# A graph layer with a dense 10000x10000 matrix on one core: loops unrolled, seven raw buffers instead of four, three hi and three lo instead of four, PSUM sets in turn, epilogue spread over the steps

## The chip, the core and the metric

The kernel runs on one core of a Trainium2 chip. The metric is the device time of one execution in microseconds (us); lower is better. TensorE (PE) multiplies into PSUM; VectorE (DVE), ScalarE (ACT) and GpSimd (POOL) do elementwise work; SyncE (SP) issues most of the DMAs. Each engine runs its own program in order, and semaphores tie the programs together.

## The reference

With N = 10000 users and as many items, HID = 128, everything in fp32:

```
h   = item_feat @ W_item.T + b_item            # [items, 128]
b   = x @ W_user.T + b_user                    # [users, 128]
y   = x + relu(adj @ h + b)                    # adj: [users, items], dense in memory, 400 MB
out = (y - mean(y)) / sqrt(var(y) + 1e-5)      # over the 128 columns
```

## The kernel before

The host hands over `adj` transposed and cut into five groups of 2000 users, so that one row of a group is 2000 contiguous fp32 numbers (8000 bytes). On the core the result stands transposed: 128 hidden columns on the partitions, 2000 users of a group along four PSUM banks of 512, 512, 512 and 464 columns.

A **step** takes one tile of 128 items (128 rows x 2000 users, 1000 KB). To keep fp32 accuracy with the matmul type fp32r, each fp32 operand is split into a rounded part `hi` and a rest `lo`, and three products are added: hi·h_hi, hi·h_lo and lo·h_hi. One step is therefore

- a load `raw <- adj_T` issued by SP (L171, L198);
- a rounding copy `hi <- raw` on ACT (`round_tile`, L268);
- a subtraction `lo <- raw - hi` on DVE (`subtract_step`, L387);
- 12 matmuls on PE (`multiply_step`, L563): four banks hi·h_hi, four hi·h_lo, four lo·h_hi. The lo product comes last, so `lo` may be later than `hi`.

A group has 80 steps: 78 full tiles, one step for the product of x with W_user ("x step"), and a "tail" step of 32 items in which three products are stacked on 96 partitions (4 matmuls); the last tile has 112 rows. 80 steps are 20 blocks of `SLOTS = 4`, and `raw`, `hi` and `lo` have four buffers each, indexed by the position in the block. SP waits for `lo_ready` of the step four earlier before it loads into a `raw` slot; ACT waits for `step_done` of the step four earlier (the whole step) before it writes a `hi` slot.

In group 0 the kernel also makes h: PE multiplies batches of four item tiles (`multiply_h`, L558, 8 matmul records a batch), DVE adds the bias, ACT rounds, DVE subtracts, woven into the blocks. The items come through `stage` in chunks of 16 tiles.

The **epilogue** of a group (relu on ACT, `y = x + relu` on POOL, L257, 16 transposes on PE, statistics on DVE, the scale, the normalising on ACT, the store by SP) is woven into fixed blocks of the next group's steps; after the last group it runs by itself. One PSUM set (`acc`) takes the sums, the other (`aux`) takes h and the transposes. So the first step of the next group waits, bank by bank, for the relu of the last group:

```
for n in range(BANKS):
    if g is not FIRST_GROUP:
        pe.wait_ge(relu_done, g * BANKS + (n - BANKS + 1))
    multiply(n, 0, h_hi[:, 0, :], hi, start=True)
```

Group 0 is written out on PE; groups 1 to 4 are one loop body on each engine (`pe.Fori(1, GROUPS)`), with inner loops over blocks on SP, ACT and DVE. The order is written by hand; no scheduler moves anything.

Of the kernel before, what the change touches and what calls it, by code (L numbers as in the profile page):

```python
# [1 line left out]

# [11 lines left out]
EPS = 1e-5  # L33

GROUPS = 5
GROUP_USERS = USERS // GROUPS
# [3 lines left out]
WIDTH = [min(BANK, GROUP_USERS - n * BANK) for n in range(BANKS)]  # L40

TAIL = 32
TAIL_ROWS = 3 * TAIL
TILES = -(-(ITEMS - TAIL) // P)
SHORT = ITEMS - TAIL - (TILES - 1) * P
H_TILES = TILES + 1

STEPS = TILES + 2
COUNTED = STEPS - 1
SLOTS = 4  # L50
BLOCKS = STEPS // SLOTS
GROUP_START = 0
FIRST_GROUP = 0
FIRST_BATCH = 0
SPECIAL = BLOCKS - 2
TAIL_SLOT, X_SLOT = 1, 2
TAIL_STEP, X_STEP = SPECIAL * SLOTS + TAIL_SLOT, SPECIAL * SLOTS + X_SLOT
LAST_SLOT, LAST_STEP = SLOTS - 1, STEPS - 1
assert STEPS % SLOTS == 0
# [3 lines left out]
LAST_BATCH = H_TILES - (H_BATCHES - 1) * BATCH  # L63
CHUNK = 4 * BATCH
CHUNKS = -(-H_TILES // CHUNK)

# [4 lines left out]
HALF_BANKS = BANKS // 2  # L71
HALF_SUBS = SUBS // 2


STATS_BLOCKS = (2, 3)
MERGE_BLOCKS = (4, 5)
RSTD_BLOCKS = (6, 7)
NORM_BLOCKS = (8, 9)
WOVEN = 10
STORE_BLOCK = 11  # L80


def build(nc, adj_T, x_T, item_T, w_item_T, w_user_T, b_item, b_user, out):
    ctx = ExitStack()
    with ctx:
# [5 lines left out]

        raw = sb("raw", [P, SLOTS, GROUP_USERS])
        hi = sb("hi", [P, SLOTS, GROUP_USERS], F32R)
        lo = sb("lo", [P, SLOTS, GROUP_USERS], F32R)
        h_hi = sb("h_hi", [P, H_TILES + 1, HID], F32R)
        h_lo = sb("h_lo", [P, H_TILES + 1, HID], F32R)
        h_tail = sb("h_tail", [TAIL_ROWS, HID], F32R)
        h_sum = sb("h_sum", [P, BATCH * HID])
        res = sb("res", [P, GROUP_USERS])
        stage = sb("stage", [P, 2, CHUNK * P])  # L100
        relu = stage[:, 0, 0:GROUP_USERS]
        norm = stage[:, 1, 0:SUBS * HID].rearrange("p (s c) -> p s c", c=HID)
# [55 lines left out]
        def banks():  # L158
            return [(n, slice(n * BANK, n * BANK + WIDTH[n])) for n in range(BANKS)]


        @block.sync
        def _(sp):
            def load_items(c, skip=0):
                first, end = c * CHUNK + skip, min((c + 1) * CHUNK, H_TILES)
                sp.dma_start(stage[:, c % 2, skip * P:(end - c * CHUNK) * P],
                             item_T[:, first * P:end * P]).then_inc(item_loaded[c % 2], 16)

            def load(g, b, j):
                row = g * ITEMS + b * (SLOTS * P) + j * P  # L170
                sp.dma_start(raw[:, j, :], adj_T[bass.ds(row, P), 0:GROUP_USERS]).then_inc(raw_loaded[j], 16)  # L171

            def load_start(g):

                for j in range(SLOTS - 1):
                    sp.wait_ge(lo_ready, g * COUNTED + (j - SLOTS + 2))
                    load(g, GROUP_START, j)
                sp.wait_ge(last_lo_ready, g * BANKS)
                load(g, GROUP_START, SLOTS - 1)

            def load_block(g, b):
                for j in range(SLOTS):
                    sp.wait_ge(lo_ready, g * COUNTED + b * SLOTS + (j - SLOTS + 1))
                    load(g, b, j)

            def load_last_blocks(g):
                for k in range(SPECIAL * SLOTS, STEPS):
                    j = k % SLOTS
                    sp.wait_ge(lo_ready, g * COUNTED + (k - SLOTS + 1))
                    if k == X_STEP:  # L190
                        source, rows = x_T[bass.ds(g * P, P), 0:GROUP_USERS], P
                    elif k == TAIL_STEP:
                        source, rows = adj_T[bass.ds(g * ITEMS + (ITEMS - TAIL), TAIL), 0:GROUP_USERS], TAIL
                    else:
                        rows = SHORT if k == LAST_STEP else P
                        first = (k if k < TAIL_STEP else k - 2) * P
                        source = adj_T[bass.ds(g * ITEMS + first, rows), 0:GROUP_USERS]
                    sp.dma_start(raw[0:rows, j, :], source).then_inc(raw_loaded[j], 16)  # L198

            def store(e, first, end):  # L200

                whole = min(end, SUBS - 1)
                rows = out[bass.ds(e * GROUP_USERS + first * P, (whole - first) * P), :]
                sp.dma_start(rows.rearrange("(s p) c -> p s c", p=P), norm[:, first:whole, :]  # L204
                             ).then_inc(out_stored, 16)
                if whole < end:
                    sp.dma_start(out[bass.ds(e * GROUP_USERS + whole * P, SUB_USERS[whole]), :],  # L207
                                 norm[0:SUB_USERS[whole], whole, :]).then_inc(out_stored, 16)


            sp.dma_start(stage[:, 0, 0:BATCH * P], item_T[:, 0:BATCH * P]).then_inc(item_first_loaded, 16)
            load(FIRST_GROUP, 0, 0)
            load_items(0, skip=BATCH)
            for j in range(1, SLOTS):
                load(FIRST_GROUP, 0, j)
            load_items(1)
            for c in range(2, CHUNKS):
                with sp.Fori(1 if c == 2 else 4 * (c - 2), 4 * (c - 1)) as b:
                    load_block(0, b)
                sp.wait_ge(h_psum_done, 4 * (c - 1))  # L220
                load_items(c)
            with sp.Fori(4 * (CHUNKS - 2), SPECIAL) as b:
                load_block(0, b)
            load_last_blocks(0)

            with sp.Fori(1, GROUPS) as g:
                load_start(g)
                with sp.Fori(1, STORE_BLOCK) as b:
                    load_block(g, b)
                sp.wait_ge(normed, g * 2)  # L230
                store(g - 1, 0, SUBS)
                with sp.Fori(STORE_BLOCK, SPECIAL) as b:
                    load_block(g, b)
                load_last_blocks(g)

            e = GROUPS - 1
            for half in range(2):
                sp.wait_ge(normed, e * 2 + half + 1)
                if half == 1:
                    sp.wait_ge(normed_too, 1)  # L240
                store(e, half * HALF_SUBS, (half + 1) * HALF_SUBS)
            sp.wait_ge(out_stored, 32 * e + 16 * 3)


        @block.gpsimd
        def _(pool):
            pool.dma_start(b_item_all[:, :], b_item.partition_broadcast(P)).then_inc(biases_loaded, 16)
            pool.dma_start(b_user_col[:, :], b_user).then_inc(biases_loaded, 16)
# [4 lines left out]

            def add_residual(e, of_banks):
                for n, cols in of_banks:
                    pool.wait_ge(relu_done, e * BANKS + n + 1)
                    pool.tensor_tensor(res[:, cols], relu[:, cols], res[:, cols], ALU.add).then_inc(y_ready, 1)  # L257

            with pool.Fori(1, GROUPS) as g:
                add_residual(g - 1, banks())  # L260
            add_residual(GROUPS - 1, (banks()[0], banks()[-1]))


        @block.scalar
        def _(act):
            def round_tile(g, b, j, rows=P):
                act.wait_ge(raw_loaded[j], g * (16 * BLOCKS) + b * 16 + 16)
                act.activation(hi[0:rows, j, :], raw[0:rows, j, :], ACT.Copy).then_inc(hi_ready, 1)  # L268

            def round_step(g, b, j, rows=P):  # L270

                act.wait_ge(step_done, g * COUNTED + b * SLOTS + (j - SLOTS + 1))
                round_tile(g, b, j, rows)

            def round_special_block(g, between=lambda: None):
                round_step(g, SPECIAL, 0)
                round_step(g, SPECIAL, TAIL_SLOT, rows=TAIL)
                between()

                act.wait_ge(raw_loaded[X_SLOT], g * (16 * BLOCKS) + 16 * (SPECIAL + 1))  # L280
                act.activation(res[:, :], raw[:, X_SLOT, :], ACT.Copy)
# [67 lines left out]
            with act.Fori(1, GROUPS) as g:  # L349
                e = g - 1  # L350

                for j in range(LAST_SLOT):
                    act.wait_ge(step_done, g * COUNTED + (j - SLOTS + 2))
                    round_tile(g, GROUP_START, j)
                    if j == 0:
                        relus(e)
# [326 lines left out]
```

## Time and profile before

| | us |
|---|---|
| time, median of 3 runs | 1183.98 |
| the runs | 1181.93, 1183.98, 1191.46 |
| profiled execution, first to last instruction (span) | 1175.1 |
| PE busy, share of the span | 1125.3, 96% |
| DVE busy | 959.1, 82% |
| ACT busy | 811.5, 69% |
| bytes moved by DMA | 416.40 MB |

Of the profiled execution the page tells the span alone; the median of the runs is 8.9 us above it, and that difference is taken as what lies around the span. The page gives busy times and a chain of waits; the trace behind it is asked for single stretches. A busy PE is a PE with modelled matmul ends, so its 96% is read together with the waits.

### The profile page before, as it was taken

What the parts mean: (1) busy time and instruction counts of PE and PEld (TensorE: products, weight loads), DVE (VectorE), ACT (ScalarE), POOL (GpSimd) and SP (SyncE); (2) the same over time, 40 slices, a digit from 0 to 9 for tenths busy, and PEclk for the clock granted to TensorE, in tenths of its full rate; (3) what the DMA queues carried; (4) which work ended last, traced back from release to release, by engine and by line L of the source; (5) the groups of instructions that cost most, each with busy time, mean ns of one, the idle gap of its engine ahead of it and who ended that gap; (6) DMA issues with size and microseconds to landing.
All of it is one profiled execution on the core that took longest, in us unless ns stands there. A gap on an engine that the chain in (4) does not pass through costs nothing.

```text
span 1175.1 us, 14913 instructions
## 1 busy us (share of the span) xinstructions
PE 1125.3 (96%) x4998; PEld 920.2 (78%) x4998; DVE 959.1 (82%) x689; ACT 811.5 (69%) x551; POOL 35.1 (3%) x26
## 2 busy tenths in 40 slices
PE   6999999999999999999999999999999799999995
PEld 5888888878877778788778878888777688887784
DVE  5898888978877789887778889888687888877796
ACT  5676666766786677766857786677666766766684
POOL 0000000010000000200000011000000300000000
PEclk9999999999999999999999999999999999999998
DMA  9999999889999999999999999999999999999993
GB/s 358 403 380 394 355 373 345 325 318 361 377 347 349 362 382 362 359 349 353 345 370 380 389 361 338 357 360 359 372 362 346 354 353 354 350 352 373 365 368 114
DMA packets 68481, 416.40 MB, mean 354 GB/s; under 512 B 6752, under 2 KB 17008, under 8 KB 68048
## 3 DMA queue, kind: packets, MB, share of 16 engines
q1 hardware_dynamic: 68080, 415.44, 93.2%
q8 instruction: 44, 0.72, 0.2%
q0 software_dynamic: 64, 0.07, 0.1%
q10 hardware_dynamic: 288, 0.13, 0.0%
q14 instruction: 5, 0.04, 0.0%
HBM read 410.49 MB, written 5.12 MB: 354 GB/s over the span
## 4 chain that ended last, share of the span: by engine, by line
DMA 34%; PE 31%; DVE 15%; ACT 12%; issue 5%; SPq 3%; ACTq 0%; POOL 0%; DVEq 0%; POOLq 0%
DMA raw<-adj_T 33%; PE acc L563 30%; DVE lo L387 13%; ACT hi L268 10%; SPq L207 2%; PE aux L558 1%; ACT stage L316 1%; DVE hi L396 1%; DMA b_user_col<-b_user 1%; SPq L171 1%; DVE stats L431 0%; DVE hi L395 0%; SPq L204 0%; ACT stage L302 0%; DVE res L469 0%
## 5 line engine op out<-in xcount | busy, mean ns | idle before, releaser
L387 DVE TENSOR_TENSOR lo<-raw,hi 128x2000 fp32r<-128x2000 f32 x390 | 876.3, 2257 | 194.5 <-ACT hi L268 191.8
L268 ACT ACTIVATE hi<-raw 128x2000 fp32r<-128x2000 f32 (+1 forms) x395 | 738.7, 1878 | 329.8 <-DMA raw<-adj_T 280.6
L563 PE MATMUL acc<-hi,h_hi 128*128 128x512 f32 (+1 forms) x1580 | 432.0, 392 | 19.7 <-issue 9.1
L563 PE MATMUL acc<-lo,h_hi 128*128 128x512 f32 (+1 forms) x1580 | 431.0, 391 | 5.8 <-DVE lo L387 5.6
L563 PE MATMUL acc<-hi,h_lo 128*128 128x512 f32 (+1 forms) x1580 | 428.2, 389 | 0.0
L563 PEld LDWEIGHTS acc<-hi,h_hi 128*128 128x128 f32 x1580 | 294.5, 189 | 86.7 <-ACT hi L268 15.8
L563 PEld LDWEIGHTS acc<-lo,h_hi 128*128 128x128 f32 x1580 | 295.1, 188 | 77.1 <-DVE lo L387 17.9
L563 PEld LDWEIGHTS acc<-hi,h_lo 128*128 128x128 f32 x1580 | 297.4, 188 | 61.5
L257 POOL TENSOR_TENSOR res<-stage,res 128x512 f32<-128x512 f32 (+1 forms) x18 | 33.2, 1880 | 1125.8 <-ACT stage L302 1125.8
L558 PE MATMUL aux<-w_item,stage 128*128 128x128 f32 x158 | 23.5, 298 | 8.8 <-DMA w_user<-w_user_T 5.8
L558 PEld LDWEIGHTS aux<-w_item,stage 128*128 128x128 f32 x158 | 22.8, 212 | 10.2 <-DMA w_user<-w_user_T 5.8
L316 ACT ACTIVATE stage<-aux,shift,rstd 128x128 f32<-128x128 f32 x76 | 27.5, 471 | 2.6 <-DVE shift L462 2.6
L302 ACT ACTIVATE stage<-acc,b_user_col 128x512 f32<-128x512 f32 (+1 forms) x20 | 13.3, 678 | 7.4 <-PE acc L563 7.2
L431 DVE BATCH_NORM_STATS2 stats<-aux 128x6 f32<-128x128 f32 x80 | 16.8, 280 | 0.0
L291 ACT ACTIVATE hi<-raw 112x512 fp32r<-112x512 f32 (+1 forms) x20 | 10.8, 610 | 5.2 <-DMA raw<-adj_T 5.2
L423 DVE TENSOR_TENSOR h_lo<-h_sum,h_hi 128x512 f32 (+2 forms) x20 | 13.6, 678 | 0.7 <-ACT h_hi L296 0.7
L415 DVE TENSOR_TENSOR h_sum<-aux,b_item_all 128x512 f32<-128x512 f32 (+1 forms) x20 | 13.5, 677 | 0.5 <-PE aux L558 0.5
L296 ACT ACTIVATE h_hi<-h_sum 128x512 f32 (+2 forms) x20 | 12.1, 607 | 1.0 <-DVE h_sum L415 1.0
L407 DVE TENSOR_TENSOR lo<-raw,hi 112x512 fp32r<-112x512 f32 (+1 forms) x20 | 12.2, 672 | 0.0
L396 DVE TENSOR_TENSOR hi<-raw,hi 32x2000 fp32r<-32x2000 f32 x5 | 11.2, 2231 | 0.1
L616 PE MATMUL aux<-ident,res 128*128 128x128 f32 x80 | 10.1, 275 | 0.5 <-POOL res L257 0.4
L616 PEld LDWEIGHTS aux<-ident,res 128*128 128x128 f32 x80 | 8.8, 139 | 1.9 <-POOL res L257 1.1
(29 smaller groups left out, 52.2 us busy)
## 6 DMA issues: line engine op xcount, KB each, us to landing
raw<-adj_T SPq DMA_DIRECT2D x385, 1000.0 KB, 6.9
raw<-x_T SPq DMA_DIRECT2D x5, 1000.0 KB, 4.8
raw<-adj_T SPq DMA_DIRECT2D x5, 875.0 KB, 5.9
out<-stage SPq DMA_DIRECT2D x4, 960.0 KB, 8.2
stage<-item_T SPq DMA_DIRECT2D x3, 1024.0 KB, 8.7
raw<-adj_T SPq DMA_DIRECT2D x5, 250.0 KB, 4.5
stage<-item_T SPq DMA_DIRECT2D x1, 960.0 KB, 8.8
stage<-item_T SPq DMA_DIRECT2D x1, 768.0 KB, 9.1
```

What stands on the lines that cost most here:

```text
L207: sp.dma_start(out[bass.ds(e * GROUP_USERS + whole * P, SUB_USERS[whole]), :], norm[0:SUB_USERS[whole], whole, :]).then_inc(out_stored, 16)
L257: pool.tensor_tensor(res[:, cols], relu[:, cols], res[:, cols], ALU.add).then_inc(y_ready, 1)
L268: act.activation(hi[0:rows, j, :], raw[0:rows, j, :], ACT.Copy).then_inc(hi_ready, 1)
L316: done = act.activation(norm[0:users, s, :], aux[0:users, n, col:col + HID], ACT.Identity, bias=shift[0:users, s:s + 1], scale=rstd[0:user ...
L387: dve.tensor_tensor(lo[0:rows, j, :], raw[0:rows, j, :], hi[0:rows, j, :].bitcast(F32), ALU.subtract).then_inc(lo_ready, 1)
L396: dve.tensor_tensor(hi[TAIL:2 * TAIL, TAIL_SLOT, :], raw[0:TAIL, TAIL_SLOT, :], rounded, ALU.subtract).then_inc(lo_ready, 1)
L415: dve.tensor_tensor(h_sum[:, 0:tiles * HID].rearrange("p (t c) -> p t c", c=HID), aux[:, bank, 0:tiles * HID].rearrange("p (t c) -> p t c" ...
L423: dve.tensor_tensor(h_lo[part].rearrange("p t c -> p (t c)"), h_sum[:, 0:tiles * HID], h_hi[part].rearrange("p t c -> p (t c)").bitcast(F3 ...
L431: done = dve.bn_stats(stats[0:users, s, :], aux[0:users, n, col:col + HID])
L558: done = pe.matmul(aux[:, q % 2, (t % BATCH) * HID:(t % BATCH + 1) * HID], stage[:, chunk % 2, at:at + P], w_item[:, :], start=True, stop= ...
L563: return pe.matmul(acc[:, n, 0:WIDTH[n]], weights, moving[0:rows, j, n * BANK:n * BANK + WIDTH[n]], start=start, stop=stop)
L616: done = pe.transpose(aux[0:users, n, col:col + HID], res[:, s * P:s * P + users], ident[:, :])
```

## The change

All loops are gone: every engine's program is a straight list made from one table of steps. The numbers of buffers part: 7 `raw`, 3 `hi`, 3 `lo`. A `hi` slot is free after the eighth matmul of its step (`hi_used`), a `lo` slot after the twelfth (`lo_used`), a `raw` slot after the subtraction of the step (`lo_ready`), seven loads earlier. The two PSUM sets take the groups in turn, and a group is transposed in its own set. x goes into `res` by its own DMA and no longer through `raw` and a copy; in group 0 its product is the first step, elsewhere step 40. The sum `y = x + relu` moves from POOL to DVE (but for one bank of the last group). Each piece of the epilogue has its own step. In the last group the last three tiles are laid out by bank on the host (`adj_last`), so that bank 0 is finished three quarters of that work earlier than bank 3.

```diff
-SLOTS = 4
+RAW, HI, LO = 7, 3, 3
+RELU_AT = 3
+ADD_AT = 4
+TRANSPOSE_AT = 6
+STATS_AT = 10
+MERGE_AT = 15
+ROOT_AT = 20
+SCALE_AT = 24
+NORM_AT = 33
+X_LOAD_AT = 22
+STORE_AT = 54
...
+        order.insert(0 if g == 0 else 40, ("x", W_TILE))
+        if g == LAST:
+            order += [("bank", n) for n in range(BANKS)]
...
+        sets = [ctx.enter_context(nc.psum_tensor(name, [P, BANKS, BANK], F32)) for name in ("even", "odd")]
+        h_psum = sets[1]
...
+            def load(st):
+                j = st.raw % RAW
+                if st.raw >= RAW:
+                    sp.wait_ge(lo_ready, RAW_STEPS[st.raw - RAW].s)
...
+            sp.dma_start(w_item[:, :], w_item_T).then_inc(w_item_loaded, 16)
+            for half in range(2):
+                cols = slice(half * 2 * BANK, min((half + 1) * 2 * BANK, GROUP_USERS))
+                sp.dma_start(res[:, cols], x_T[0:P, cols]).then_inc(x_half_loaded[half], 16)
             load_items(0, skip=BATCH)
+            for st in STEPS:
+                if st.g == 0 and st.kind != "x":
+                    if st.tile == 2:
+                        load_items(1)
...
+                if st.g > 0 and st.k == X_LOAD_AT:
+                    sp.wait_ge(transposed, st.g * BANKS)
+                    sp.dma_start(res[:, :], x_T[st.g * P:(st.g + 1) * P, 0:GROUP_USERS]).then_inc(x_loaded, 16)
+                if st.g > 0 and st.k == STORE_AT:
+                    sp.wait_ge(normed, st.g)
+                    store(st.g - 1, 0, SUBS)
+                if st.kind != "x":
+                    load(st)
...
+            def round_step(st):
+                j = st.s % HI
+                if st.s > HI:
+                    act.wait_ge(lo_ready, st.s - HI)
+                if st.s >= HI:
+                    act.wait_ge(hi_used, st.s - HI + 1)
...
+                if st.kind == "tail":
+                    act.activation(hi[2 * TAIL:3 * TAIL, j, :], rounded, ACT.Copy)
+                act.activation(hi[0:st.rows, j, 0:st.width], rounded, ACT.Copy).then_inc(hi_ready, 1)
...
+                pe.wait_ge(hi_ready, st.s)
                 for n in range(BANKS):
+                    multiply(st.g, n, h_hi[rows, tile, :], hi[rows, j, COLS[n]], start=st.k == 0)
                 for n in range(BANKS):
+                    done = multiply(st.g, n, h_lo[rows, tile, :], hi[rows, j, COLS[n]])
+                done.then_inc(hi_used, 1)
+                pe.wait_ge(lo_ready, st.s)
+                for n in range(BANKS):
+                    done = multiply(st.g, n, h_hi[rows, tile, :], lo[rows, of_lo, COLS[n]], stop=last)
+                done.then_inc(lo_used, 1)
...
+            by_bank = GROUP_STEPS[LAST][-BANKS:]
+            multiply_bank(by_bank[0])
+            multiply_bank(by_bank[1])
+            multiply_bank(by_bank[2], between=turn_first)
```

How the rows of the programs move is seen at three places. First SP, which issues the loads: here its loop over the blocks of a later group before (`raw` is the load buffer, `lo_ready` counts DVE's subtractions).

```order
L228 UNCONDITIONAL_BRANCH
L228 ISA
L171 ISA [waits lo_ready]
L171 DMA raw<-adj_T 128x2000
L183 REGISTER_ALU
L171 ISA [waits lo_ready]
L171 DMA raw<-adj_T 128x2000
```

And the same engine now, in one later group (`res` takes x, `stage` holds the rows to be stored):

```order
L217 DMA raw<-adj_T 128x2000 [waits lo_ready] x27
L244 DMA res<-x_T 128x2000 [waits transposed]
L217 DMA raw<-adj_T 128x2000 [waits lo_ready] x31
L222 DMA out<-stage 128x15x128 [waits normed]
L226 DMA out<-stage 80x128
L217 DMA raw<-adj_T 128x2000 [waits lo_ready] x19
```

The register work and the branches are gone, and x and the store stand in the one queue ahead of 53 and 22 later loads of the group.

Second PE at the end of a group, before (`acc` takes the sums of every group):

```order
L563 MATMUL acc<-hi,h_hi 128x464 [waits last_lo_ready]
L563 MATMUL acc<-hi,h_lo 128x464
L563 MATMUL acc<-lo,h_hi 128x464
L639 UNCONDITIONAL_BRANCH
L639 ISA
L571 ISA [waits lo_ready]
L563 MATMUL acc<-hi,h_hi 128x512 [waits relu_done]
L563 MATMUL acc<-hi,h_lo 128x512
```

And now, between the same two groups (`even` and `odd` are the two PSUM sets):

```order
L527 MATMUL even<-lo,h_hi 128x512 [waits lo_ready]
L527 MATMUL even<-lo,h_hi 128x512 x2
L527 MATMUL even<-lo,h_hi 128x464
L527 MATMUL odd<-hi,h_hi 128x512 [waits hi_ready,h_sum_ready]
L527 MATMUL odd<-hi,h_hi 128x512 x2
L527 MATMUL odd<-hi,h_hi 128x464
L527 MATMUL odd<-hi,h_lo 128x512 x3
```

The branch and the wait for the relu are gone; the next group begins in the other set.

Third DVE in the first 15 steps of a later group, now (`res` is x and then y, `stats` the statistics). Before, the sums stood on POOL, and the statistics of two banks at a time stood ahead of steps 8 and 12.

```order
L409 TENSOR_TENSOR res<-stage,res 128x464 [waits relu_done]
L386 TENSOR_TENSOR lo<-raw,hi 128x2000 [waits hi_ready,lo_used] x3
L413 BN_STATS stats<-even 128x6 [waits transposed]
L413 BN_STATS stats<-even 128x6 x3
L386 TENSOR_TENSOR lo<-raw,hi 128x2000 [waits hi_ready,lo_used]
L413 BN_STATS stats<-even 128x6 [waits transposed]
L413 BN_STATS stats<-even 128x6 x3
L386 TENSOR_TENSOR lo<-raw,hi 128x2000 [waits hi_ready,lo_used]
```

One bank's sum now follows each of steps 4 to 7, and one bank's statistics each of steps 10 to 13.

## Rows read from the trace of the kernel before

**Rows 1.** The page: span, and all that DMA moved.
```profile
span 1175.1 us, 14913 instructions
...
DMA packets 68481, 416.40 MB, mean 354 GB/s; under 512 B 6752, under 2 KB 17008, under 8 KB 68048
```

**Rows 2.** Waits, whole span: who waited for whom, total us, times, longest.
```profile
ACT hi L268 <- DMA raw<-adj_T: 280.6, 284, 3.8
...
PEld acc L563 <- issue: 11.8, 4, 4.5
```

**Rows 3.** Waits of SP's queue, whole span, same columns.
```profile
SPq L171 <- DVE lo L387: 766.9, 342, 11.4
```

**Rows 4.** Chain that ended last, in order: start us, us, what, how many.
```profile
27.96 10.87 PE acc L563 x48
39.73 10.87 PE acc L563 x48
...
950.04 67.97 PE acc L563 x300
```

**Rows 5.** Timeline at a group's end: start us, us, engine, line, op [idle before].
```profile
474.29 0.37 PE L563 MATMUL acc<-lo,h_hi 112*128 112x464 f32 x1
...
477.33 0.49 PE L563 MATMUL acc<-hi,h_hi 128*128 128x512 f32 x1 [2.68 <-issue]
...
488.31 1.91 PE L616 MATMUL aux<-ident,res 128*128 128x128 f32 x16
```

**Rows 6.** Windows: busy us (count) of each engine, PEclk, DMA share, GB/s.
```profile
0.00:15.00 15.00, 5.86 (x24) 5.27 (x24) 3.69 (x7) 5.42 (x5) 1.93 (x8) 1.00 0.82 296
...
10.00:20.00 10.00, 7.80 (x34) 6.89 (x35) 8.60 (x8) 8.47 (x7) 0.00 (x0) 1.00 1.01 426
16.00:246.00 230.00, 230.00 (x1084) 193.29 (x1085) 200.53 (x121) 161.19 (x106) 0.50 (x1) 1.00 0.97 373
350.00:425.00 75.00, 71.67 (x305) 55.99 (x304) 55.95 (x26) 46.86 (x26) 0.00 (x0) 1.00 0.96 359
```

**Rows 7.** Timeline at the start: the first matmuls for h, the first step.
```profile
5.84 2.08 PE L558 MATMUL aux<-w_item,stage 128*128 128x128 f32 x8 [5.84 <-DMA w_user<-w_user_T]
...
15.98 0.47 PE L563 MATMUL acc<-hi,h_hi 128*128 128x512 f32 x1 [1.33 <-DVE lo L387]
```

**Rows 8.** Instructions on tile raw: ns min/median/max, first and last start us.
```profile
L268 ACT ACTIVATE hi<-raw x395: 1848/1878/1914, 11.7 to 1150.2; 128x2000 fp32r<-128x2000 f32 x196, 32x2000 fp32r<-32x2000 f32 x2
L387 DVE TENSOR_TENSOR lo<-raw,hi x390: 2208/2242/3373, 13.6 to 1152.1; 128x2000 fp32r<-128x2000 f32 x195
```

**Rows 9.** Page, groups of instructions: line, engine, op | busy us, mean ns.
```profile
L431 DVE BATCH_NORM_STATS2 stats<-aux 128x6 f32<-128x128 f32 x80 | 16.8, 280 | 0.0
...
L407 DVE TENSOR_TENSOR lo<-raw,hi 112x512 fp32r<-112x512 f32 (+1 forms) x20 | 12.2, 672 | 0.0
...
L439 DVE BATCH_NORM_AGGREGATE moments<-stats 128x2 f32<-128x6 f32 x80 | 6.4, 153 | 0.0
```

**Rows 10.** Page, DMA issues: count, KB each, median us to landing.
```profile
raw<-adj_T SPq DMA_DIRECT2D x385, 1000.0 KB, 6.9
...
out<-stage SPq DMA_DIRECT2D x4, 960.0 KB, 8.2
```

**Rows 11.** Timeline at the end: tail step, last landing, last matmul, last sum, last store.
```profile
1142.49 1.18 PE L563 MATMUL acc<-hi,h_tail 96*128 96x512 f32 x4 [0.32 <-DVE hi L396]
...
1153.06 2.15 ACT L291 ACTIVATE hi<-raw 112x512 fp32r<-112x512 f32 x4 [0.97 <-DMA raw<-adj_T]
...
1159.63 0.37 PE L563 MATMUL acc<-lo,h_hi 112*128 112x464 f32 x1
...
1160.76 1.51 POOL L257 TENSOR_TENSOR res<-stage,res 128x464 f32<-128x464 f32 x1 [0.69 <-ACT stage L302]
...
1171.36 0.62 SPq L207 DMA_DIRECT2D out<-stage  x1
```

**Rows 12.** DMA queues in 16 to 246 us: packets, MB, share.
```profile
q8 instruction: 9, 0.15, 0.2%
```

More of the change, by code:

```diff
@@ L20 @@
 from contextlib import ExitStack
+from dataclasses import dataclass
 import numpy as np
@@ L69, with items_of, all_steps, build @@
 SUBS_PER_BANK = BANK // P
[L71 to L83, printed above, removed]
+def items_of(tile):
+    if tile == TAIL_TILE:
+        return ITEMS - TAIL, TAIL
+    if tile == SHORT_TILE:
+        return FULL * P, SHORT
+    return (tile if tile < TAIL_TILE else tile - 2) * P, P
+@dataclass
+class Step:
+    g: int
+    k: int
+    s: int
+    kind: str
+    tile: int
+    rows: int
+    width: int
+    raw: int
+    lo: int
+def all_steps():
+    steps, raws, los = [], 0, 0
+    for g in range(GROUPS):
+        tiles = list(range(H_TILES if g < LAST else FIRST_BANK_TILE))
+        order = [("tail" if t == TAIL_TILE else "tile", t) for t in tiles]
+        order.insert(0 if g == 0 else 40, ("x", W_TILE))
+        if g == LAST:
+            order += [("bank", n) for n in range(BANKS)]
+        for k, (kind, t) in enumerate(order):
+            rows = P if kind in ("x", "bank") else items_of(t)[1]
+            width = BANK_TILES * WIDTH[t] if kind == "bank" else GROUP_USERS
+            steps.append(Step(g, k, len(steps), kind, t, rows, width,
+                              -1 if kind == "x" else raws, -1 if kind == "tail" else los))
+            raws += kind != "x"
+            los += kind != "tail"
+    return steps
+STEPS = all_steps()
+GROUP_STEPS = [[st for st in STEPS if st.g == g] for g in range(GROUPS)]
+RAW_STEPS = [st for st in STEPS if st.raw >= 0]
+LO_STEPS = [st for st in STEPS if st.lo >= 0]
+LO_UNTIL = [sum(st.g <= g for st in LO_STEPS) for g in range(GROUPS)]
+RELU_AT = 3
[8 more added lines that the diff above has]
+STORE_AT = 54
+def build(nc, adj_T, adj_last, x_T, item_T, w_item_T, w_user_T, b_item, b_user, out):
     ctx = ExitStack()
@@ L173, in load_start @@
[L173 to L198, printed above, removed]
@@ L200, in store @@
             def store(e, first, end):
                 whole = min(end, SUBS - 1)
-                rows = out[bass.ds(e * GROUP_USERS + first * P, (whole - first) * P), :]
+                rows = out[e * GROUP_USERS + first * P:e * GROUP_USERS + whole * P, :]
                 sp.dma_start(rows.rearrange("(s p) c -> p s c", p=P), norm[:, first:whole, :]
@@ L222, in _ @@
[L222 to L234, printed above, removed]
@@ L252, in _ @@
                                base=0, pattern=[[-1, P]], channel_multiplier=1).then_inc(ident_ready, 1)
[L254 to L261, printed above, removed]
+            pool.wait_ge(relu_done, LAST * BANKS + 3)
@@ L264, in _ @@
+            pool.tensor_tensor(res[:, COLS[2]], relu[:, COLS[2]], res[:, COLS[2]], ALU.add).then_inc(y_too_ready, 1)
         @block.scalar
         def _(act):
[L266 to L273, printed above, removed]
@@ new lines, in take_relu, with take_root, normalise @@
+            def take_relu(e, n):
+                act.activation(relu[:, COLS[n]], sets[e % 2][:, n, 0:WIDTH[n]], ACT.Relu,
+                               bias=b_user_col[:, 0:1]).then_inc(relu_done, 1)
+            def take_root(nth, first, end):
+                act.wait_ge(merged, nth)
+                act.activation(std[:, first:end], moments[:, first:end, 1], ACT.Sqrt, bias=eps_col[:, 0:1]
+                               ).then_inc(std_ready, 1)
+            def normalise(e, first, end):
+                for s in range(first, end):
+                    users = SUB_USERS[s]
+                    done = act.activation(norm[0:users, s, :], turned(e, s), ACT.Identity,
+                                          bias=shift[0:users, s:s + 1], scale=rstd[0:users, s:s + 1])
+                return done
@@ new lines, in _ @@
+            dve.tensor_tensor(res[:, COLS[3]], relu[:, COLS[3]], res[:, COLS[3]], ALU.add).then_inc(y_ready, 1)
+            for part in range(6):
+                make_scale(LAST + 1, 0, 2 * SUBS_PER_BANK, part)
+            for half in range(2):
+                dve.wait_ge(transposed, LAST * BANKS + 4 + half)
+                first = 3 * SUBS_PER_BANK + half * SUBS_PER_BANK // 2
+                take_stats(LAST, first, first + SUBS_PER_BANK // 2)
+            dve.wait_ge(stats_taken, LAST * BANKS + 5)
@@ new lines, in _ @@
+            merge_stats(2 * SUBS_PER_BANK, SUBS)
+            for part in range(6):
+                make_scale(LAST + 2, 2 * SUBS_PER_BANK, SUBS, part)
+            dve.wait_ge(shift_ready, LAST + 2)
+            for s in range(SUBS - SUBS_PER_BANK // 2, SUBS):
+                users = SUB_USERS[s]
+                done = dve.tensor_scalar(norm[0:users, s, :], turned(LAST, s), rstd[0:users, s:s + 1],
+                                         shift[0:users, s:s + 1], ALU.mult, ALU.add)
+            done.then_inc(normed_too, 1)
@@ L620, in _, with transpose, transpose_bank @@
+            def transpose(e, first, end):
+                for s in range(first, end):
+                    done = pe.transpose(turned(e, s), res[:, s * P:s * P + SUB_USERS[s]], ident[:, :])
+                done.then_inc(transposed, 1)
+            def transpose_bank(e, n):
+                transpose(e, n * SUBS_PER_BANK, (n + 1) * SUBS_PER_BANK)
+            pe.wait_ge(w_item_loaded, 16)
             pe.wait_ge(ident_ready, 2)
             multiply_h(0)
+            pe.wait_ge(w_lo_ready, 1)
@@ L622, in _ @@
+            multiply_first()
             multiply_h(1)
[L623 to L634 removed]
```

627 lines of the change are left out of this document (293 added, 334 removed).

## The prediction, made before the change was run

> **What bounds the kernel now.** The page first: a span of 1175.1 us and 416.40 MB [rows 1]. Then the price of a step on PE, from the chain of waits. Its longest unbroken run of PE is 300 matmuls, 25 steps, in 67.97 us, so a step costs 2.72 us when PE waits for nothing [rows 4]. In group 0 four steps and one batch of h start 11.77 us after the four before (27.96 to 39.73); less four steps of 2.72 a batch of h costs 0.89.
>
> From these prices the whole of PE's work follows. The first step starts at 16.0 [rows 7]. 395 steps at 2.72 are 1074.4 us; the 17 batches of h behind that moment 15.1; five tail steps at 1.18 [rows 11] 5.9; four times 16 transposes at 1.9 [rows 5] 7.6. That ends at 1119.0. The last matmul ended at 1159.63 + 0.37 = 1160.0 [rows 11]. So **PE lost 41 us between its first and its last step**, and another 15.1 us pass behind its last matmul.
>
> Where were the 41 lost? In group 0, PE was busy for all of 230 us [rows 6], so it is in groups 1 to 4. ACT waited 280.6 us for landings, in 284 waits [rows 2], and SP waited 766.9 us for DVE to give back a raw slot [rows 3]: the next load is often issued too late. A load takes 6.9 us from issue to landing [rows 10]; of four slots one is being rounded and one subtracted, so about two loads are under way, 5.4 us of PE's work. From 350 to 425 us PE was busy for 71.67 of 75 us while DMA moved 359 GB/s [rows 6]. PE asks for 1.024 MB in 2.72 us, 376 GB/s. A smaller part is the end of a group: PE then sat 2.68 us on "issue" [rows 5], that is, on no semaphore, where its loop branches back; such waits of its weight loads make 11.8 us in 4 cases [rows 2].
>
> **Can DMA give more than 376?** The window that tells is 10 to 20 us, where SP had put seven loads in the queue without waiting: 426 GB/s at a DMA share of 1.01 [rows 6], while PE, ACT and DVE were at work. The Trainium skill, "DMA: Bandwidth & Descriptors", section Bandwidth, says that transfers between HBM and SBUF are bound by HBM at about 358 GB/s per core; that speaks against this change. By that rule 416.40 MB would take 1163 us, an estimate from the page. These 10 us are above it, so I go by the window.
>
> **The change, part by part.**
>
> *Seven raw slots.* Five loads may now be under way instead of two: 13.6 us of PE's work against 6.9 us to land. At 426 GB/s all bytes need 977 us, well below PE's work. So the loads stop setting the pace, and the landing waits of ACT no longer reach PE. A store takes 8.2 us [rows 10] in the same queue, and x 2.4; 13.6 covers either. SP's own new waits (transposes at step 22, normalised rows at step 54) stand about seven steps ahead of PE but behind work of steps 6 to 9 and 33 to 40: no cost.
>
> *No branch, sets in turn.* The gaps at group ends go. The branch is not there, and the first step writes a set that is free. Both are in the 41.
>
> *Three hi and three lo.* PE frees hi of step s-3 at 1.81 us into that step (8 of 12 matmuls). Rounding takes 1.88 and subtracting 2.24 [rows 8], with two hand-overs of about 0.2, so hi of step s is there at 3.9 and lo at 6.3. PE wants them at 8.2 and 10.0. **DVE may thus fall 3.7 us behind before PE waits.** No cost in plain steps.
>
> *Epilogue on DVE.* A plain subtraction leaves 2.72 - 2.24 = 0.48 of slack, perhaps 0.3 with hand-overs. Steps 4 to 7 add a sum of 0.67 (sized like a 512-column subtraction), steps 10 to 13 four statistics of 0.28 each, step 15 sixteen merges of 0.153 [rows 9]. DVE falls behind by 4 x 0.2 to 0.4, then 4 x 0.6 to 0.8, then 2.0 to 2.2, and wins back 0.9 to 1.4 in steps 8, 9 and 14. It ends 3.8 to 6.1 behind, against 3.7: PE waits 0 to 2.4 in each of four groups, 0 to 10 in all; nearest to small, since the means of rows 9 are longer than the spacing inside a run. I take 3.5.
>
> *Tail step.* ACT now copies twice (1.88 each) where DVE did a shorter copy. Its stack is ready at 1.81 + 3.76 + 2.24 + 0.4 = 8.2, when PE wants it: 0 to 1 us, five times. I take 2.5.
>
> *Start.* The x step comes first, behind 1 MB of x. Then PE wants the third batch of h, whose items stand behind two raw tiles: w and bias 0.2, x 1.0, items 0.5, tiles 2.0, items 0.5, together 4.3 MB. Before, 296 GB/s on average had brought 4.4 MB by 15.0 us [rows 6]. With 0.5 for the hand-over and 0.9 to 2.1 for the batch (8 matmuls took 2.08 at the start [rows 7]) the second step starts at 16.1 to 17.1; I take 16.5. If the queue ran at 426 from the start it would be 13. So a step is won and 0.5 lost again.
>
> *By bank at the end.* The matmuls are the same, with 8 transposes (1.0) between them. Behind the last matmul stand relu, sum, 4 transposes, statistics, scale, normalising and a store, as before. The sum of the last bank takes 0.67 on DVE for 1.51 on POOL [rows 11], so 15.1 becomes 14.2. It could be 11, if the fewer statistics behind the end count in full, and 16.5, if the second root queues on ACT behind eight normalisings.
>
> **Sum.** 16.5 + 394 x 2.72 (1071.7) + 15.1 + 5.9 + 7.6 + 1.0 = 1117.8; with 6 of waits 1123.8; with 14.2 a span of 1138. Against the profiled span that is 37 less. The median of the runs stands 8.9 above that span, so the time is **1147 us**, 3.1% below the median of 1183.98.
>
> **Rivals.**
>
> *Level (DMA and PE in step).* 359 GB/s came at a share of 0.96 [rows 6]; if full queues bring only 359 / 0.96 = 374, the bytes need 1113 us, and two stages of nearly the same length wait for each other in turn. For: group 0 moved 373 at a share of 0.97. Against: there PE itself set the pace, busy for 230 of 230 us, and asked for no more. Half of the 41 stays: 1147 + 20 - 6 = 1161.
>
> *Cap (more slots do not fill the queue).* If 359 is all that the memory gives over long stretches, 416.40 MB take 1160 us. The last load landed at 1153.1 of 1175.1, so 22 us follow: a span of 1182, a time of 1191, 0.6% above now. The change would then not do what it says. For: stretches of 75 us at that rate with PE waiting. Against: 426 for 10 us and 373 for 230. The rule of the page on DMA named above is this rival; with its 358 in place of 359 the time would be 1194, an estimate, and the 10 us at 426 do not agree with it.
>
> *Instruction fetch (slower).* PE's program is now straight for all five groups. In 230 us of group 0, 9 blocks of instructions were fetched [rows 12], for all engines; over 1120 us that is some 44. If, behind a deeper queue of loads, each came as late as the code did at a loop's end (2.68 us), PE would lose 118 us: 1265. It decides from 14 late blocks on, where the 37 are eaten. Against: PE ran group 0 from straight code without a gap, also from 16 to 20 us with the queue full.
>
> **Chances.** Forecast 0.72, level 0.12, cap 0.10, fetch 0.06. The forecast's own range: start 13 to 17.5, waits 0 to 15, end 11 to 16.5 give spans of 1125 to 1150, times of 1134 to 1159. With the level case the range is 1134 to 1168, which leaves out cap, fetch and the edges, not over 2 in 10. This kernel tells 1% from no change (1172 to 1196 counts as same): forecast and level, less a little for a level case above 1172, give 0.83 for faster, 0.11 for same, 0.06 for slower.
>
> **What the next profile would show.** PE without gaps at the four group ends (no "issue" waits above 1 us), and steps of 2.72 almost throughout. ACT waiting for PE's `hi_used` instead of landings: the 280.6 should fall below 100. DMA at 365 to 370 GB/s over the span at a share no higher than now, since PE asks for no more. A last matmul near 1124 and 14 us behind it. DVE's lag would show as PE waiting for `lo` in steps 10 to 18 of a group, and there alone. I am wrong if ACT still waits over 200 us for landings with PE waiting behind it (level or cap), if PE waits on "issue" inside a group (fetch), or if the second step starts after 20 us.

## The result and the profile after

| | before | after |
|---|---|---|
| time, median of 4 runs, us | 1182.95 | **1131.66** |
| the runs | 1177.21 to 1191.46 | 1131.37 to 1133.09 |
| span of the profiled execution | 1175.1 | 1129.1 |

The ratio is 0.9561, 95% interval 0.9503 to 0.9619. The forecast was 1147 (1134 to 1168): the direction was right, the forecast time was 15 us too long, and the measured one lies 2.3 us below the range. The page of the changed kernel (the groups' columns: busy us, mean ns, idle before and its releaser):

```profile
span 1129.1 us, 12525 instructions
PE 1108.8 (98%) x4998; PEld 921.3 (82%) x4998; DVE 951.6 (84%) x664; ACT 813.6 (72%) x538; POOL 2.0 (0%) x7
DMA packets 69737, 416.43 MB, mean 369 GB/s; under 512 B 6992, under 2 KB 17376, under 8 KB 69680
q8 instruction: 39, 0.64, 0.2%
...
q14 instruction: 18, 0.15, 0.0%
...
PE 98%; DMA 1%; ACT 0%; DVE 0%; SPq 0%; issue 0%; ACTq 0%
raw<-adj_T SPq DMA_DIRECT2D x382, 1000.0 KB, 6.7
```

Nearly the same bytes as in [rows 1] (416.43 MB for 416.40), and a chain of waits that is PE for 98%. The waits over the whole span (who for whom, total us, times, longest) are to be read beside [rows 2]:

```profile
ACT hi L286 <- PE even L527: 160.3, 171, 1.7
...
ACT hi L286 <- PE odd L527: 107.6, 124, 1.3
...
ACT hi L286 <- DMA raw<-adj_T: 10.6, 12, 1.9
```

ACT now waits for PE to give back a `hi` slot. Waits for landings took 280.6 us of ACT's time before and take 10.6 now. From 16 to 1107 us (busy us and count of PE, PEld, DVE, ACT, POOL, then PEclk, DMA share, GB/s) PE has no gap at all:

```profile
16.00:1107.00 1091.00, 1091.00 (x4917) 906.76 (x4918) 931.70 (x603) 795.15 (x509) 0.00 (x0) 1.00 0.97 376
```

The 376 GB/s are what PE asks for. The start and the end, from the timeline (start, us, engine, line, op [idle before]):

```profile
15.97 1.16 PE L522 MATMUL odd<-w_item,stage 128*128 128x128 f32 x8 [2.12 <-DMA stage<-item_T]
16.89 1.16 PE L527 MATMUL even<-hi,h_hi 128*128 128x512 f32 x4
...
1115.85 0.79 PE L527 MATMUL even<-lo,h_hi 128*128 128x464 f32 x3
...
1119.77 2.91 ACT L313 ACTIVATE stage<-even,shift,rstd 128x128 f32<-128x128 f32 x8 [2.44 <-DVE shift L444]
...
1122.53 0.34 ACT L307 ACTIVATE std<-moments,eps_col 128x8 f32<-128x8 f32 x1
```

The second step starts at 16.89, the last matmul of a sum ends at 1116.64, and 12.5 us follow.

### The profile page after: what moved, and what is told of

It is laid out like the page before. It is cut to its first block, busy times and chain, and to the rows that moved or that the text cites. A ratio compares the mean times of both kernels' runs of the same rounds, so it can differ in the third digit from the quotient of the medians.

```text
span 1129.1 us, 12525 instructions
## 1 busy us (share of the span) xinstructions
PE 1108.8 (98%) x4998; PEld 921.3 (82%) x4998; DVE 951.6 (84%) x664; ACT 813.6 (72%) x538; POOL 2.0 (0%) x7
## 2 busy tenths in 40 slices
DMA packets 69737, 416.43 MB, mean 369 GB/s; under 512 B 6992, under 2 KB 17376, under 8 KB 69680
## 4 chain that ended last, share of the span: by engine, by line
PE 98%; DMA 1%; ACT 0%; DVE 0%; SPq 0%; issue 0%; ACTq 0%
PE even L527 57%; PE odd L527 38%; PE odd L522 1%; DMA stage<-item_T 1%; PE even L577 0%; ACT stage L313 0%; PE odd L577 0%; SPq L217 0%; DVE stats L413 0%; SPq L232 0%; DVE res L492 0%; SPq L205 0%; SPq L229 0%; DVE check L436 0%; DVE rstd L440 0%
## 5 line engine op out<-in xcount | busy, mean ns | idle before, releaser
L286 ACT ACTIVATE hi<-raw 128x2000 fp32r<-128x2000 f32 (+2 forms) x396 | 741.8, 1876 | 295.2 <-PE even L527 160.3
L527 PE MATMUL even<-hi,h_hi 128*128 128x512 f32 (+1 forms) x948 | 258.1, 392 | 0.0
L527 PE MATMUL even<-hi,h_lo 128*128 128x512 f32 (+1 forms) x948 | 256.1, 390 | 0.0
L527 PE MATMUL even<-lo,h_hi 128*128 128x512 f32 (+1 forms) x948 | 253.5, 389 | 0.0
L527 PEld LDWEIGHTS even<-hi,h_lo 128*128 128x128 f32 x948 | 178.6, 188 | 36.7
L527 PEld LDWEIGHTS even<-lo,h_hi 128*128 128x128 f32 x948 | 178.1, 188 | 36.6
L527 PEld LDWEIGHTS even<-hi,h_hi 128*128 128x128 f32 x948 | 176.8, 189 | 35.1
L527 PE MATMUL odd<-hi,h_hi 128*128 128x512 f32 (+1 forms) x632 | 169.7, 390 | 0.0
L527 PE MATMUL odd<-lo,h_hi 128*128 128x512 f32 (+1 forms) x632 | 169.0, 389 | 0.0
L527 PE MATMUL odd<-hi,h_lo 128*128 128x512 f32 (+1 forms) x632 | 168.8, 388 | 0.0
L386 DVE TENSOR_TENSOR hi<-raw,hi 32x2000 fp32r<-32x2000 f32 x5 | 11.2, 2232 | 11.0 <-ACT hi L286 11.0
L394 DVE TENSOR_TENSOR h_sum<-odd,b_item_all 128x512 f32<-128x512 f32 (+1 forms) x20 | 13.6, 678 | 2.9 <-PE odd L522 2.9
L403 DVE TENSOR_TENSOR h_lo<-h_sum,h_hi 128x512 fp32r<-128x512 f32 (+1 forms) x20 | 13.6, 678 | 0.0
```

Source lines behind the costliest of these rows:

```text
L286: act.activation(hi[0:st.rows, j, 0:st.width], rounded, ACT.Copy).then_inc(hi_ready, 1)
L386: dve.tensor_tensor(to, raw[rows, of_raw, cols], hi[rows, j, cols].bitcast(F32), ALU.subtract).then_inc(lo_ready, 1)
L394: dve.tensor_tensor(h_sum[:, 0:tiles * HID].rearrange("p (t c) -> p t c", c=HID), h_psum[:, q % 2, 0:tiles * HID].rearrange("p (t c) -> p ...
L403: dve.tensor_tensor(h_lo[part].rearrange("p t c -> p (t c)"), h_sum[:, 0:tiles * HID], h_hi[part].rearrange("p t c -> p (t c)").bitcast(F3 ...
L527: return pe.matmul(sets[g % 2][:, n, 0:WIDTH[n]], weights, moving, start=start, stop=stop)
```

## The experiments

**Which part of the change is it?** Theory: a `raw` slot is held for landing + rounding + subtraction, and the number of slots has to cover that in steps of PE. Rivals: the loops, the buffers of `hi` and `lo`, the new order (sets in turn, x first, the epilogue spread). Four kernels were run in one series (the kernel before there: 1186.38, 1178.79 to 1195.67):

```diff
 # raw4
-RAW, HI, LO = 7, 3, 3
+RAW, HI, LO = 4, 3, 3
 # raw4_hl4:  4, 4, 4        raw5:  5, 3, 3
 # before_unrolled (the kernel before; the same for every loop of every engine)
...
-            with act.Fori(1, GROUPS) as g:
+            for g in range(1, GROUPS):
...
```

> The changed kernel with 4 raw slots instead of 7, all else as changed. Slots theory (late loads were most of the 41 us that PE lost): about 30 us come back, 1155 to 1168. Order theory (branches, the relu wait and POOL beside DVE were most of it; the slots hardly matter): at most 5 us come back, 1131 to 1137.

> The changed order with the old buffering, 4 raw, 4 hi, 4 lo. Slots theory: as with 4 raw and 3 hi, since PE frees hi and lo early enough, 1153 to 1168. Order theory: 1129 to 1137. If it is well below the run with 4 raw and 3 hi, the third hi and lo slot was the narrow place there and not raw.

> The changed kernel with 5 raw slots. Three loads may be under way, 8.2 us of PE's work against 6.7 us to land. Slots theory: most of the loss is already gone, 1133 to 1148. Order theory: 1131 to 1135.

> The kernel before with every loop written out, its buffers and its order kept: no branch, no register work. Slots theory: only the waits on issue at the group ends go, 10 to 15 us, 1166 to 1174. Order theory, if the loops were the main thing: 1135 to 1150. Should it be no faster than before, the branch was hidden behind the wait for the relu.

| kernel | time, us | ratio to before | landing, median us |
|---|---|---|---|
| raw4 | 1171.22 | 0.9862 (0.9820 to 0.9904) | 6.8 |
| raw4_hl4 | 1162.54 | 0.9810 (0.9744 to 0.9875) | 6.9 |
| raw5 | 1132.57 | 0.9562 (0.9525 to 0.9599) | 6.3 |
| before_unrolled | 1185.67 | 0.9986 (0.9957 to 1.0015) | 6.9 |

The fifth slot is worth 39 us against raw4 and 30 against raw4_hl4; the sixth and seventh are worth nothing that these runs show. Three of the four missed their ranges: raw4 lies 3 above that of the slots theory, raw5 0.4 below it, and before_unrolled 12 above. raw5 lies in the range of the order theory too; it is raw4 that speaks against that theory. Waits, first raw4, then raw4_hl4, then before_unrolled:

```profile
ACT hi L286 <- DMA raw<-adj_T: 239.2, 236, 5.2
DVE lo L386 <- ACT hi L286: 184.2, 259, 4.9
```

```profile
ACT hi L286 <- DMA raw<-adj_T: 284.8, 294, 4.2
```

```profile
ACT hi L268 <- DMA raw<-adj_T: 271.1, 266, 3.9
DVE lo L387 <- ACT hi L268: 194.4, 261, 3.5
```

Unrolling did shorten the group's end. At the end of group 1 PE's gap is a wait of 0.76 for DVE's `lo`, where [rows 5] had 2.68 on "issue":

```profile
478.78 0.50 PE L563 MATMUL acc<-hi,h_hi 128*128 128x512 f32 x1 [0.76 <-DVE lo L387]
```

The total didn't move, so the loops were not the cause. With four raw slots, three `hi` and `lo` instead of four cost 8.7 us, though the intervals of raw4 and raw4_hl4 overlap: ACT waits 90 us for PE instead of 28, and it is likely, but not shown, that the raw slot is given back later for it.

The order is a part of the gain. raw4_hl4 has the old four of every buffer and only the new order, and it is 24 us below the kernel before. Which part of the order does this was not tried, and ACT's waits for landings (284.8 us for 280.6) don't show it.

**Does the fifth slot do it alone?** The kernel before, unrolled, with five `raw` and, for the room, three `lo`; epilogue, sets and order are untouched:

```diff
+RAW, LO = 5, 3
-        raw = sb("raw", [P, SLOTS, GROUP_USERS])
+        raw = sb("raw", [P, RAW, GROUP_USERS])
...
+                at = g * STEPS + b * SLOTS + j
+                act.wait_ge(raw_loaded[at % RAW], 16 * (at // RAW + 1))
```

> The kernel before with its loops written out, five load buffers in place of four and, for the room, three lo in place of four (DVE then waits for PE's step three earlier); the epilogue in blocks, one PSUM set for the sums, x through raw and the sum on POOL all stay. Theory A (the number of load buffers alone sets the pace: one buffer's round is landing 6.9 + rounding 1.88 + subtraction 2.24 = 11.0 us, which four steps of PE, 10.9, do not cover and five, 13.6, do): the landing waits of ACT fall from 271 us below 40, PE loses 3 to 8 us in its steps instead of 41, a span of 1135 to 1145, a time of 1137 to 1147. Theory B (sets in turn and the spread epilogue are needed as well): over 1155, with PE waiting at the group ends.

It took 1142.81 (1141.42 to 1144.50), ratio 0.9641 (0.9597 to 0.9686). Waits:

```profile
ACT hi L255 <- PE acc L563: 225.8, 259, 3.6
...
ACT hi L255 <- DMA raw<-adj_T: 47.4, 58, 3.8
```

Theory A holds: the time is in its range and 43 us below before_unrolled, with 47 us of landing waits for the 40 expected. So the fifth slot is enough for most of the gain without the new order. It takes away a part of what the order takes away with four slots: by themselves they give 43 and 24 us, together 54 (raw5). What the other parts add to the fifth slot is 11 us of span (1140.2 against 1129.1), and the trace says where. One window of a later group, then the chain at the start and the last matmul, then the chain at the start of the changed kernel:

```profile
454.00:672.00 218.00, 216.66 (x965) 179.38 (x964) 184.63 (x129) 158.68 (x107) 5.00 (x4) 1.00 0.96 376
```

```profile
16.18 12.40 PE acc L563 x48
28.58 0.89 PE aux L558 x8
29.47 10.87 PE acc L563 x48
```

```profile
1124.74 0.37 PE L563 MATMUL acc<-lo,h_hi 112*128 112x464 f32 x1
```

```profile
28.90 10.88 PE even L527 x48
```

In before_raw5 PE lost 1.3 us in each of four groups (5.3), which sets in turn and the spread epilogue take away together (they weren't tried apart). Its fifth step starts at 29.47, where the changed kernel starts its sixth at 28.90: 3.3 us from the start, where the x step now comes first. Behind its last matmul lie 15.1 us against 12.5: 2.6. Together this is 11.2.

**Fewer still, and the limit of DMA.** In the stream kernels a full tile's third product and subtraction cover only bank 0; the rest of them is left out. raw3, stream7 and stream4 are one run each.

```diff
 # raw3:  RAW, HI, LO = 3, 3, 3
 # stream7; stream4 the same with RAW = 4
-                rows, cols, of_raw = slice(0, st.rows), slice(0, st.width), st.raw % RAW
+                rows, cols, of_raw = slice(0, st.rows), slice(0, BANK if st.kind == "tile" else st.width), st.raw % RAW
...
-                for n in range(BANKS):
+                for n in range(1):
                     done = multiply(st.g, n, h_hi[rows, tile, :], lo[rows, of_lo, COLS[n]], stop=last)
```

> The changed kernel with three load buffers. Theory (a buffer's round, landing + rounding 1.88 + subtraction 2.24 + 0.1 of hand-overs, shared by the buffers, sets a step's time as soon as it is above 2.72): with a landing of 6.3 to 6.8 a step takes 3.5 to 3.7 us and the span is 1400 to 1480. Should loads land faster because fewer are under way (4.5 us), 2.9 a step and 1180. Rival (three loads already reach what the memory gives, as four do): as with four, 1160 to 1180.

> The changed kernel with the third product and the subtraction of full tiles left to one bank of four (a part of the computation is left out): PE then has 9 matmuls a step, some 2.04 us, and asks for 502 GB/s. What DMA moves is then its own limit with seven buffers. Theory A (426 GB/s, as at 10 to 20 us in the kernel before, is sustained): a span of 980 to 1010. Level: 374 GB/s at a full share, 1113 + 22, a span of 1125 to 1140, as long as now. Cap: 359 GB/s, 1160 + 22.

> As the run with nine matmuls a step and the subtraction on one bank (the rest of the third product is left out), with four load buffers in place of seven. There DMA moved 410 to 414 GB/s, 2.49 us a step. Theory (the round of a buffer decides, and it is 1.5 us shorter here: landing 6.8 + 1.88 + 0.70 + 0.1 = 9.5, a quarter of it 2.37): four buffers are enough, a span of 1035 to 1060. Rival (four loads cannot fill the queue, whatever the round): 370 GB/s as with four buffers in the full kernel, 1120 to 1150.

raw3 took 1303.63 with a median landing of 4.8: a slot's round, shared by three, is (4.8 + 1.88 + 2.24 + 0.1) / 3 = 3.0 a step. Its window:

```profile
16.00:1107.00 1091.00, 1018.10 (x4280) 776.24 (x4281) 812.00 (x542) 684.01 (x436) 0.00 (x0) 0.99 0.89 326
```

That is 4280 matmuls where the changed kernel did 4917, so a step took 2.72 x 4917 / 4280 = 3.1. The rule holds, but a landing isn't a constant. It fell to 4.8 where fewer loads were under way, and it was 14.1 in stream7, where seven slots kept the queue full. So the step could not be worked out beforehand, and the span of 1301 lies between my two cases, 1180 and 1400 to 1480. stream7 took 1040.15: its span of 1038.1 is 28 above theory A there and far below level and cap. Windows of it:

```profile
454.00:672.00 218.00, 200.14 (x798) 146.59 (x797) 71.84 (x146) 171.97 (x111) 0.00 (x0) 0.98 1.01 410
672.00:890.00 218.00, 197.98 (x793) 147.34 (x792) 71.00 (x133) 170.70 (x110) 0.00 (x0) 0.97 1.01 412
```

At a full share DMA moved 410 to 412 GB/s for 218 us on end, twice. stream4 took 1067.92, a span 5 us above my range and far from its rival: with the short subtraction the round is (7.0 + 1.88 + 0.70 + 0.1) / 4 = 2.4 a step, and four slots nearly fill the queue. So four loads are not too few as such; it is the round of a slot against the step that decides.

**Is DVE's slack what the prediction said?**

```diff
 # bunch
...
-                    if STATS_AT <= st.k < STATS_AT + BANKS:
-                        n = st.k - STATS_AT
+                    if st.k == MERGE_AT:
+                        for n in range(BANKS):
...
 # hl2:  RAW, HI, LO = 7, 2, 2       hi3_lo2:  7, 3, 2
```

> The changed kernel with all 16 statistics of an epilogue in one piece at step 15, in front of the merges, instead of four in each of steps 10 to 13. If DVE's slack against PE is the 3.7 us of the prediction, statistics and merges (4.5 + 2.4 us) put it 5 to 7 us behind and PE waits 1 to 3 us in each of four groups: 4 to 12 us longer. Rival (the steps before give DVE more of a lead than the model has): the same time within 1 us, and no wait of PE for lo.

> The changed kernel with two hi and two lo buffers (seven raw). By the model of the prediction the rounding may then be 1.6 us late and the subtraction 1.0 before PE waits, and the four sums of 0.67 and the statistics of an epilogue are more than that: a span of 1144 to 1155, with PE waiting for lo in steps 4 to 18 of a group, and ACT no more than one step ahead. Rival (PE, ACT and DVE stay in step whatever the slack): 1131 to 1134.

> The changed kernel with two lo buffers and still three hi. With two of each the only waits of PE were 2.5 us at each of the five tail steps, where ACT copies twice into one hi slot, and a lower granted clock behind each. Theory (the second hi buffer was the cause): 1131 to 1133, and no wait at the tail steps. Rival (the subtraction is held by lo): 1145 to 1155 with waits for lo in steps 4 to 18.

bunch took 1133.34, where 4 to 12 us more than the changed kernel were expected; its span of 1129.9 is 0.8 more. DVE's timeline there, then PE's:

```profile
501.42 2.24 DVE L386 TENSOR_TENSOR lo<-raw,hi 128x2000 fp32r<-128x2000 f32 x1 [0.50 <-ACT hi L286]
503.57 3.25 DVE L413 BATCH_NORM_STATS2 stats<-odd 128x6 f32<-128x128 f32 x16
506.86 1.17 DVE L418 BATCH_NORM_AGGREGATE moments<-stats 128x2 f32<-128x6 f32 x16
507.95 4.36 DVE L386 TENSOR_TENSOR lo<-raw,hi 128x2000 fp32r<-128x2000 f32 x2
```

```profile
509.12 1.07 PE L527 MATMUL even<-hi,h_lo 128*128 128x512 f32 x4
510.21 1.17 PE L527 MATMUL even<-lo,h_hi 128*128 128x512 f32 x4
```

Without the two pieces the next subtraction would have come 2.7 us behind the last one, at 504.1. It came 3.8 late, at 507.95, and PE's `lo` matmuls started 1.09 after the group of matmuls before them, where 0.9 is usual, so 0.2 late. At this place the slack of 3.7 was right. The work was overpriced: 16 statistics take 3.25, 0.20 each, where their mean of [rows 9] says 0.28, and 16 merges 1.17, 0.07 for 0.153. In a run each starts before the one ahead of it has ended.

hl2 took 1153.50, inside the expected range for another reason than expected: PE does not wait for `lo` in steps 4 to 18. It waits at the tail steps, where ACT copies twice into one of two slots. Timeline, then windows around one of five such waits:

```profile
448.79 1.07 PE L527 MATMUL odd<-lo,h_hi 128*128 128x512 f32 x4
452.39 1.50 PE L527 MATMUL odd<-hi,h_tail 96*128 96x512 f32 x4 [2.53 <-DVE hi L386]
453.69 1.87 PE L527 MATMUL odd<-hi,h_hi 112*128 112x512 f32 x4
455.35 1.59 PE L527 MATMUL odd<-hi,h_lo 112*128 112x512 f32 x4
456.78 1.07 PE L527 MATMUL odd<-lo,h_hi 112*128 112x512 f32 x4
```

```profile
448.00:452.00 4.00, 1.86 (x9) 1.20 (x7) 1.90 (x1) 3.82 (x3) 0.00 (x0) 1.00 0.97 372
452.00:456.00 4.00, 3.61 (x10) 2.91 (x11) 2.63 (x3) 1.87 (x1) 0.00 (x0) 0.63 0.65 222
```

hi3_lo2 took 1133.63 (2 runs), 0.6 above its range, and has no such wait: having two `hi` slots instead of three was the cause.

**A version that takes up what is left:**

```diff
 # best
+                if st.g == 0 and st.kind != "x" and st.tile % BATCH == 1 and st.tile // BATCH + 2 < H_BATCHES:
+                    multiply_h(st.tile // BATCH + 2)     # was at st.tile % BATCH == 0
...
-            normalise(LAST, 0, 2 * SUBS_PER_BANK).then_inc(normed, 1)
+            normalise(LAST, 0, SUBS_PER_BANK)
             take_root(LAST + 2, 2 * SUBS_PER_BANK, SUBS)
+            normalise(LAST, SUBS_PER_BANK, 2 * SUBS_PER_BANK).then_inc(normed, 1)
```

> The changed kernel with two moves in the order: PE multiplies a batch of h one step later (behind the second step of a block and not ahead of the first), and in the last epilogue ACT takes the second root between the normalisings of bank 0 and bank 1, not behind both. Theory (the 2.12 us that PE waits for item rows at 13.85 to 15.97, and the 1.3 us between the second moments at 1121.2 and their root at 1122.5, are the last waits that work can fill): 2 and 1.1 us less, a time of 1128 to 1129.5. Rival (the second step waits for its raw tile instead, and the stores end as late as now): within 0.7 us of the changed kernel's 1131.7.

It took 1129.69 (1129.03 to 1130.19, 6 runs), 0.2 above its range, ratio 0.9532 (0.9506 to 0.9559). Every run is below every run of the changed kernel, though the two were not timed side by side and their intervals overlap. The root's move gave 1.3 (11.2 us behind the last matmul for 12.5). The start gave 0.3 for the expected 2. PE waits there after all, though for `lo` and not for a raw tile as the rival said:

```profile
14.47 1.15 PE L528 MATMUL even<-hi,h_hi 128*128 128x512 f32 x4
15.45 1.06 PE L528 MATMUL even<-hi,h_lo 128*128 128x512 f32 x4
17.52 1.18 PE L528 MATMUL even<-lo,h_hi 128*128 128x512 f32 x4 [1.00 <-DVE lo L387]
...
19.35 1.15 PE L528 MATMUL even<-hi,h_hi 128*128 128x512 f32 x4
```

The second step starts 2.4 earlier and then waits for its own `lo`, and the third (19.35, in the changed kernel 19.68) is hardly earlier.

## Why the prediction was right, and where it was wrong

- **The step that failed is the last: "The median of the runs stands 8.9 above that span."** I added all of it to the new span as what lies around it. The runs list their spans now, and 1.7 to 2.5 us lie around a span (1131.37 is 2.3 above 1129.1; a run of the kernel before of 1188.46 is 1.9 above its 1186.6). The other 6.6 say how quick the profiled execution was: its 1175.1 is below all 37 spans of the kernel before that are listed beside the experiments (1176.6 to 1201.7), and its mean granted clock, 0.993, above all of theirs (0.982 to 0.991). The change takes this away too: the runs of the kernel before spread over 17 us in one series, those of raw5 over 2. What the slower executions lose stays open. Longer waits of ACT for landings alone are not it: before_unrolled, as slow as the kernel before, has a span 9.7 longer than the profiled 1175.1 and less of them (271.1 us for 280.6). With 2.3 for 8.9 the forecast would have been 1140, and the range 1127 to 1152 for the spans of 1125 to 1150 that I had given the forecast; the measured span of 1129.1 lies in those.
- **Seven raw slots: right in mechanism and size.** 41 us of PE's work was lost. The fifth slot gives 43 in the kernel before, and in the changed one 39 (raw4) or 30 (raw4_hl4). "Two loads under way" against the landing is better said with the slot's round: 6.9 + 1.88 + 2.24 + 0.1 = 11.1 against 4 x 2.72 = 10.9. With these medians four slots were 0.2 us short, and a landing later than the median cost more. In group 0, where four steps and a batch of h take 11.77, four slots cover the round, and there PE had no gap. Five give 13.6; two of the seven are spare.
- **Waits of 6: measured none** (1091.00 of 1091). The slack of 3.7 was right; the durations were means and not spacings. The transposes also lengthen PE's steps (in the chain of the changed kernel pieces of 12 matmuls start at 479.77, 482.97, 486.12 and 489.27, over 3.1 us apart for a step of 2.72), and DVE has more time in them.
- **The rest of the sum.** The second step at 16.9 for 16.5. The last sum's matmul ended at 1116.6, forecast 1123.8: 6 of that are the waits; of the small terms that remain, the tail steps are the largest that was found, 0.99 from the tail's first matmul to the next step's (445.61 to 446.60 us), priced 1.18, five times. The end took 12.5, within 11 to 16.5, for 14.2. The sum is 7.2 + 1.7 + 6.6 = 15.5, for the 15.3 between forecast and measurement.
- **No branch, sets in turn.** The gaps went, but the "issue" waits were no price of their own: before_unrolled lost them and gained nothing. With the fifth slot there, sets in turn and the spread epilogue are worth 5.3 us. With four slots the whole new order is worth 24 (raw4_hl4), of which the prediction has only the group ends, the start and the end.
- **Level and cap** fell: 376 GB/s without a wait of PE, and 410 to 412 where more was asked. The Trainium skill, "DMA: Bandwidth & Descriptors", section Bandwidth, names 358 GB/s as what binds, but also a measurement of 425 for 16 MB by a core whose neighbour idles, and the 358 as each core's share when both stream; I had weighed the first sentence alone. With one core at work these windows, at 410 to 412, contradict the first and come near the second.
- **Fetch** fell: no gap of PE from 16 to 1107 us. The two instruction queues brought 57 packets (39 and 18), where the page of the kernel before has 49 (44 and 5); the 44 forecast had counted one of the two queues.

## What to carry over

Count what a buffer is held for, from the issue of its load to its release, and divide by the step of the engine that sets the pace. Here this gave 4.1; five buffers were enough, and four cost a spread of times as well as their mean. Take the landing from a run and expect it to move with the number of buffers (4.8 us with three, 6.3 with five, 14.1 with seven and a full queue). Before a forecast for the median is made from one profiled execution, ask how far that execution stands from the others: what lies around the span was 1.7 to 2.5 us in every run here, and the rest of the difference can vanish with the change. Price short instructions by their spacing in a run, not by their mean duration.

## What was not expected of the hardware

A wait of PE can cost more than its length. After the 2.53 us in hl2 above, the granted clock of the next 4 us was 0.63, that is, partly 1.2 GHz for 2.4, and four matmuls took up to 1.87 for 1.07. Five such waits make 13 us, hl2 is 18 to 21 us longer than the two spans of hi3_lo2 (1130.2, 1133.0), and PE's busy time is 7 longer (1116.4 for 1109.4). It does not follow every wait: behind the 2.68 us of [rows 5] the kernel before kept its clock, as the first two of these windows show. At the ends of its next two groups it did not: behind waits of 2.32 us (up to 704.29) and 4.08 us (up to 935.59) the clock was 0.77 and 0.57.

```profile
474.00:478.00 4.00, 1.32 (x7) 0.82 (x6) 1.01 (x2) 3.99 (x5) 4.00 (x4) 1.00 1.00 354
478.00:482.00 4.00, 4.00 (x20) 3.32 (x19) 4.00 (x2) 3.34 (x3) 2.95 (x1) 1.00 0.66 230
...
706.00:710.00 4.00, 4.00 (x15) 3.22 (x14) 4.00 (x2) 3.00 (x3) 2.31 (x1) 0.77 0.50 140
...
936.00:940.00 4.00, 4.00 (x13) 3.20 (x12) 4.00 (x3) 1.87 (x1) 4.00 (x2) 0.57 0.86 312
```

So the length of the wait alone does not decide, since 2.32 lost the clock and 2.68 did not; what does stays open. Whether the clock is part of what the runs of the kernel before vary by (mean granted clock 0.982 to 0.991 in those beside the experiments, 0.995 to 0.997 in the changed kernel's) is not shown: a run of 1178.79 has 0.986 and one of 1188.46 has 0.991.
